# Attention inner step on TensorE: transposes first, mask matmul last

## The chip, the cores and the metric

The kernel runs on one core of a Trainium2 chip, as one launch. The metric is device time in microseconds (us) of that launch, smaller is better. A core has five engines that run their own instruction lists side by side and meet at semaphores: TensorE (matmuls and transposes; weight loads are instructions of their own, shown as PEld beside PE), VectorE (DVE), ScalarE (ACT), GpSimd (POOL) and SyncE (SP, which here issues DMAs).

## The reference

Four layers follow one another on x of shape (2, 2048, 512): a transformer block with adaptive normalization, a domain adapter, a rotation, and a condition-routed feed-forward net. The change lies in the attention of the first. Cut to that:

```
q, k, v = x @ Wq + bq, x @ Wk + bk, x @ Wv + bv       # split into 16 heads of 32
scores = einsum('bhqd,bhkd->bhqk', q / sqrt(32), k) + attention_bias
scores = where(src_mask, -inf, scores)                # bias: (2, 16, 2048, 2048) in fp32
probs  = softmax(scores, axis=-1)
ctx    = einsum('bhqk,bhkd->bhqd', probs, v)
x      = x + (ctx @ Wo + bo)
```

## The kernel before

The program has four phases, each with its own buffers: projections, attention, feed-forward, adapter and routed net. Attention takes 512 tiles of 128 query rows (2 batches, 16 heads, 16 tiles) against 2048 keys, in chunks of 512 keys: 4 chunks to a tile, 2048 chunks in all. Heads outermost, the two batches within a head form one pair of 128 chunks, and TensorE's list is one unrolled pair in a loop over the heads (the first and the last pair stand apart).

A chunk passes through these hands:
- TensorE: the score matmul, q against k (`scores_ahead`, L792 in the list; 128x512, fp32), opens one of two banks `b_s_bank`; the mask matmul (L797; a diagonal of -1e30 in bf16 against the mask in fp8) adds to the same bank and closes it, and raises `qk_done`.
- VectorE: `score` (L640) waits for `qk_done`, adds the bias to the bank, keeps a running minimum, writes `b_scores` in SBUF and raises `scored`, which frees the bank. After a tile's fourth chunk `row_shift` (L645) makes the row's shift.
- ScalarE: the exponential (L706) over half a tile, in place, after the shift.
- TensorE: four transposes of 128x128 fp32 (`turn`) into one of four banks `b_t_bank`, then `transposed` is raised.
- ScalarE: copies the bank to `b_probs` (L713), raises `copied`. GpSimd (L631, three chunks of four) or VectorE (L651, the first of a tile, `split`) makes the low part of the probabilities.
- TensorE: `contexts`: for each of four key blocks a product of V with the top part (L783, 99 columns) and one with the low part (L784, 66 columns), bf16, into `b_o_bank`. After four tiles VectorE scales and sums a group (L658, L660, L667).

The order on TensorE is written out by hand in `step(h, i)`. Step i issues the score and the mask matmul of chunk i + 2 (two banks ahead), the transposes of chunk i - 7 (`T_LAG`) and the products of chunk i - 12 (`PV_LAG`). Each has its waits in front: the score matmul waits until VectorE has done chunk i (`scored`), the transposes for the exponential and for their bank, the products for the low part. In the first 7 steps there are no transposes yet, in the first 12 no products; the last steps have no scores.

For the steps below, in the order in which they stand now: S is the score matmul (L792), T1 and T2 the first two transposes (L795), M the mask matmul (L797), T3 and T4 the other two (L799), then P1, L1 to P4, L4 the products with the top and with the low part (L783, L784).

Of the kernel before, what the change touches and what calls it, by code (L numbers as in the profile page):

```python
# [502 lines left out]
def attention_phase(nc, S, B, io, q2_dram, k2_dram, v_dram, mask8_dram, ctx_dram):  # L503
# [21 lines left out]
    with ExitStack() as ctx:  # L525
# [4 lines left out]
        ident = sb("b_ident", [P, P])  # L530
# [27 lines left out]
        transposed, copied = sem("b_transposed"), sem("b_copied")  # L558
# [175 lines left out]
        @block.tensor  # L734
        def _(pe):

            def scores_ahead(h, i):

                r = i + SB
                b, q, c = r // PER_HEAD % B, r // NCK % NQ, r % NCK  # L740
                if q == 0 and c == 0:
                    pe.wait_ge(head_loaded[b], (h + r // PAIR + 1) * (16 * HEAD_DMAS))
                if isinstance(h, int) and h == 0:
                    if r == NCK:
                        pe.wait_ge(group_mask, 16)
                    if r == U * NCK:
                        pe.wait_ge(mask_loaded[0], 16)
                    if r == PER_HEAD:
                        pe.wait_ge(mask_loaded[1], 16)
                pe.wait_ge(scored, h * PAIR + i + 1)  # L750
                return s_bank[r % SB], qst[b][:, bass.ts(q, P)], kst[b][:, bass.ts(c, BANK)], \
                    mask[b][:, q, bass.ts(c, BANK)]

            def turn(h, i):

                r = i - T_LAG
                w, c = r // NCK % RING, r % NCK
                if c % 2 == 0:
                    pe.wait_ge(exp_done, h * (PAIR // 2) + (r // 2 + 1))
                old = r - TB  # L760
                if not isinstance(h, int) or h * PAIR + old >= 0:
                    pe.wait_ge(copied, h * PAIR + old + 1)
                    if c == 0:
                        pe.wait_ge(dve_low, h * (PAIR // NCK) + (old // NCK + 1))
                return [(t_bank[c][:, k * P:(k + 1) * P], scores[w][:, c * BANK + k * P:c * BANK + (k + 1) * P])
                        for k in range(NB)]

            def contexts(h, i):

                r = i - PV_LAG  # L770
                t, c = r // NCK, r % NCK
                b, u, par = r // PER_HEAD % B, t % U, t % 2
                out = o_bank[t // U % 2][:, u * VP:(u + 1) * VP]
                if u == 0 and c == 0 and (not isinstance(h, int) or h * PAIR + r >= 2 * U * NCK):
                    pe.wait_ge(o_scaled, h * (PAIR // (U * NCK)) + (t // U - 1))
                if c == 0:
                    pe.wait_ge(dve_low, h * (PAIR // NCK) + (t + 1))
                else:
                    pe.wait_ge(pool_low, h * (PAIR // NCK * (NCK - 1)) + (t * (NCK - 1) + c))
                for k in range(NB):  # L780
                    keys = slice(k * P, (k + 1) * P)
                    block_v = vh[b][:, c * NB + k, :]
                    pe.matmul(out, top[par][:, c, keys], block_v, start=(c == 0 and k == 0), stop=False)  # L783
                    last = pe.matmul(out[:, 0:2 * HV], low[par][:, c, keys], block_v[:, 0:2 * HV], start=False,  # L784
                                     stop=(c == NCK - 1 and k == NB - 1))
                last.then_inc(pv_done, 1)

            def step(h, i, scoring=True, turning=True, adding=True):

                if scoring:  # L790
                    s_out, q_in, k_in, m_in = scores_ahead(h, i)
                    pe.matmul(s_out[:, :], q_in, k_in, start=True, stop=False)  # L792
                blocks = turn(h, i) if turning else []
                for out, source in blocks[:2]:
                    pe.transpose(out, source, ident[:, :])  # L795
                if scoring:
                    pe.matmul(s_out[:, :], mask_diag[:, :], m_in, start=False, stop=True).then_inc(qk_done, 1)  # L797
                for out, source in blocks[2:]:
                    last_turn = pe.transpose(out, source, ident[:, :])  # L799
                if turning:  # L800
                    last_turn.then_inc(transposed, 1)
                if adding:
                    contexts(h, i)

            pe.wait_ge(ident_ready, 2)
            pe.wait_ge(head_loaded[0], 16 * HEAD_DMAS)
            pe.wait_ge(first_mask, 16)
            for c in range(SB):
                pe.matmul(s_bank[c][:, :], qst[0][:, 0:P], kst[0][:, bass.ts(c, BANK)], start=True, stop=False)
                pe.matmul(s_bank[c][:, :], mask_diag[:, :], mask[0][:, 0, bass.ts(c, BANK)], start=False, stop=True  # L810
                          ).then_inc(qk_done, 1)
            for i in range(PAIR):
                step(0, i, turning=i >= T_LAG, adding=i >= PV_LAG)
            with pe.Fori(1, H - 1) as h:
                for i in range(PAIR):
                    step(h, i)
            for i in range(PAIR + PV_LAG):
                step(H - 1, i, scoring=i < PAIR - SB, turning=i < PAIR + T_LAG)
# [919 lines left out]
```

## Time and profile before

| what | us |
|---|---|
| median of 3 runs | 4910.45 (4904.9 to 4911.18) |
| the profiled execution, its own time | 4908.67 |
| its span, first to last instruction | 4906.9 |
| TensorE busy in the span | 4577.2 (93%) |
| TensorE weight loads | 3401.5 (69%) |
| VectorE | 2817.5 (57%) |
| ScalarE | 2658.8 (54%) |
| GpSimd | 1955.3 (40%) |
| attention | from 439 to 3099 |

The profile is one execution. Its page gives busy times of the engines, of the span and in 40 slices, the DMA queues, the chain of work that ended last, and the costliest groups of instructions with the idle time before them and what ended it. The other views are queries on the same trace: groups of a stretch, waits, a timeline of single instructions, and busy times by stretch. A matmul's record lasts longer than the time that it keeps the next one from starting, since matmuls are pipelined: what one costs is read from its start to the next one's start. A timeline merges equal neighbours: "x2" is two instructions, from the first one's start.

### The profile page before, as it was taken

How to read it: one execution, taken by the hardware profiler on the slowest of the kernel's cores; microseconds unless marked ns; L12 is line 12 of the kernel's file. 1: busy time of each engine (PE TensorE's matmuls, PEld its weight loads, DVE VectorE, ACT ScalarE, POOL GpSimd, SP SyncE). 2: the span in 40 equal slices, each digit the busy share in tenths (PEclk: the TensorE clock that was granted, in tenths of full speed). 3: DMA queues.
4: the chain of work that ended last, by engine and by line, in shares of the span. 5: the costliest groups of instructions: out<-in, count | busy, mean ns of one | idle time of the engine just before them, and what ended most of it. 6: DMA issues, size and time to landing. Idle time of an engine off the chain costs nothing. (4 is left out here: it accounts for less than half of the span.)

```text
span 4906.9 us, 106856 instructions
## 1 busy us (share of the span) xinstructions
PE 4577.2 (93%) x34800; PEld 3401.5 (69%) x34800; DVE 2817.5 (57%) x7276; ACT 2658.8 (54%) x3791; POOL 1955.3 (40%) x1813
## 2 busy tenths in 40 slices
PE   6886999999999999999999999699999998799998
PEld 5664888888888888888888888555555554344443
DVE  5673777777777777777777777422222222745443
ACT  2333888888888888888888888311111111222221
POOL 2232665565566556655565566300000000222210
PEclk9897999999999999999999999799999999999999
DMA  5768776777677676767676766311111102100000
GB/s 170 221 211 285 262 247 233 236 245 228 240 231 249 229 246 231 249 229 246 225 251 225 248 232 228 118 26 26 26 26 26 26 9 86 56 26 26 26 17 17
DMA packets 273190, 789.16 MB, mean 161 GB/s; under 512 B 85488, under 2 KB 135152, under 8 KB 198512
## 3 DMA queue, kind: packets, MB, share of 16 engines
q1 hardware_dynamic: 248976, 756.61, 46.7%
q10 hardware_dynamic: 23904, 27.66, 1.9%
q8 instruction: 287, 4.70, 0.4%
q14 instruction: 23, 0.19, 0.0%
HBM read 695.72 MB, written 88.47 MB: 160 GB/s over the span
## 5 line engine op out<-in xcount | busy, mean ns | idle before, releaser
L631 POOL TENSOR_TENSOR b_low<-b_probs 128x512 f16<-128x512 f32 x1536 | 1585.2, 1042 | 1089.3 <-ACT b_probs L713 1089.3
L640 DVE CUSTOM_DVE_ANT_0 b_scores<-b_s_bank,b_scores 128x512 f32<-128x512 f32 x2048 | 1408.5, 688 | 671.8 <-PE b_s_bank L797 597.1
L713 ACT ACTIVATE b_probs<-b_t_bank 128x512 f32<-128x512 f32 x2048 | 1215.2, 594 | 477.8 <-PE b_t_bank L799 477.7
L706 ACT ACTIVATE b_scores<-b_scores,b_shift 128x1024 f32<-128x1024 f32 x1024 | 1167.8, 1141 | 19.1 <-DVE b_lifted L645 19.1
L792 PE MATMUL b_s_bank<-b_kst,b_qst 128*128 128x512 f32 x2046 | 985.0, 482 | 44.6 <-issue 30.3
L783 PE MATMUL b_o_bank<-b_vh,b_probs 128*128 128x99 bf16 x8192 | 893.6, 208 | 1.4 <-POOL b_low L631 1.3
L784 PE MATMUL b_o_bank<-b_vh,b_low 128*128 128x66 bf16 x8192 | 865.4, 194 | 0.0
L799 PE MATMUL b_t_bank<-b_ident,b_scores 128*128 128x128 f32 x4096 | 783.8, 273 | 0.0
L795 PE MATMUL b_t_bank<-b_ident,b_scores 128*128 128x128 f32 x4096 | 781.8, 272 | 0.1
L797 PE MATMUL b_s_bank<-b_mask,b_mask_diag 128*128 128x512 fp8e4 x2046 | 779.1, 381 | 0.0
L783 PEld LDWEIGHTS b_o_bank<-b_vh,b_probs 128*128 128x128 bf16 x8192 | 714.9, 98 | 1.7 <-POOL b_low L631 1.7
L799 PEld LDWEIGHTS b_t_bank<-b_ident,b_scores 128*128 128x128 f32 x4096 | 577.2, 141 | 179.9 <-issue 1.8
L784 PEld LDWEIGHTS b_o_bank<-b_vh,b_low 128*128 128x128 f16 x8192 | 667.6, 98 | 23.8 <-issue 0.2
L795 PEld LDWEIGHTS b_t_bank<-b_ident,b_scores 128*128 128x128 f32 x4096 | 572.6, 140 | 145.8 <-issue 1.8
L1093 PE MATMUL c_y_bank<-c_w,c_ff 128*128 128x512 f32 x1024 | 440.9, 592 | 1.6 <-DVE c_ff L1030 1.6
L792 PEld LDWEIGHTS b_s_bank<-b_kst,b_qst 128*128 128x128 f32 x2046 | 390.5, 191 | 49.3 <-issue 32.1
L1123 PE MATMUL c_f_bank<-c_hT,c_w 128*128 128x512 f32 x1536 | 367.1, 402 | 22.8 <-ACT c_hT L1059 22.8
L651 DVE TENSOR_TENSOR b_low<-b_t_bank,b_probs 128x512 f16<-128x512 f32 x512 | 354.2, 692 | 41.6 <-ACT b_probs L713 4.6
L987 POOL TENSOR_TENSOR c_x1b<-c_x,c_b_row 128x512 f32<-128x512 f32 x32 | 43.5, 1390 | 823.7 <-DMA x<-c_x1b 807.7
L1093 PEld LDWEIGHTS c_y_bank<-c_w,c_ff 128*128 128x128 f32 x1024 | 194.5, 190 | 246.4 <-issue 244.4
L1123 PEld LDWEIGHTS c_f_bank<-c_hT,c_w 128*128 128x128 f32 x1536 | 299.6, 196 | 89.0 <-issue 14.0
L1030 DVE SCALAR_TENSOR_TENSOR c_ff<-c_f_bank,c_cols,c_sig 128x512 f32<-128x512 f32 x128 | 96.1, 751 | 275.3 <-ACT c_sig L1069 275.3
(198 smaller groups left out, 4083.5 us busy)
## 6 DMA issues: line engine op xcount, KB each, us to landing
b_scores<-in_fside SPq DMA_DIRECT2D x512, 1024.0 KB, 5.3
b_qst<-q SPq DMA_DIRECT2D x128, 256.0 KB, 8.3
b_kst<-k SPq DMA_DIRECT2D x128, 256.0 KB, 9.0
q<-a_parts SPq DMA_DIRECT2D x32, 512.0 KB, 3.7
k<-a_parts SPq DMA_DIRECT2D x32, 512.0 KB, 10.5
v<-a_v_out ACTq DMA_DIRECT2D x8, 1584.0 KB, 18.1
b_vh<-v SPq DMA_DIRECT2D x32, 396.0 KB, 12.3
xada<-a_xada SPq DMA_DIRECT2D x8, 1024.0 KB, 14.1
```

Source lines behind the costliest of these rows:

```text
L631: pool.tensor_tensor(low[par][:, c, :], probs[par][:, c, :], top[par][:, c, :], ALU.subtract).then_inc(pool_low, 1)
L640: dve.tensor_tensor_reduce(scores[w][:, cols], s_bank[c % SB][:, :], scores[w][:, cols], -1.0, 3.0e38, ALU.add, ALU.min, chunk_min[w % 2][ ...
L706: act.activation(scores[w][:, cols], scores[w][:, cols], ACT.Exp, bias=shift[w][:, 0:1], scale=-1.0).then_inc(exp_done, 1)
L713: act.activation(probs[w % 2][:, c, :], t_bank[c][:, :], ACT.Copy).then_inc(copied, 1)
L783: pe.matmul(out, top[par][:, c, keys], block_v, start=(c == 0 and k == 0), stop=False)
L784: last = pe.matmul(out[:, 0:2 * HV], low[par][:, c, keys], block_v[:, 0:2 * HV], start=False, stop=(c == NCK - 1 and k == NB - 1))
L792: pe.matmul(s_out[:, :], q_in, k_in, start=True, stop=False)
L795: pe.transpose(out, source, ident[:, :])
L797: pe.matmul(s_out[:, :], mask_diag[:, :], m_in, start=False, stop=True).then_inc(qk_done, 1)
L799: last_turn = pe.transpose(out, source, ident[:, :])
L1093: last = pe.matmul(y_bank[s][:, :], ff[:, k, s * P:(s + 1) * P], w2[:, k, :], start=(k == 0), stop=(k == KF - 1))
L1123: out = pe.matmul(f_bank[f % 2][:, :], w1[:, wp, k, f * P:(f + 1) * P], hT[:, hp, k, :], start=(i == 0), stop=(i == len(passes) - 1))
```

## The change

The body of `step` is reordered: all four transposes first, then the score matmul, then the products with V, and the mask matmul last. No instruction is added or removed, no buffer, lag or semaphore changes; each wait stays in front of the same instruction, so it moves with it.

```
             def step(h, i, scoring=True, turning=True, adding=True):

+                blocks = turn(h, i) if turning else []
+                for out, source in blocks:
+                    last_turn = pe.transpose(out, source, ident[:, :])
+                if turning:
+                    last_turn.then_inc(transposed, 1)
                 if scoring:
                     s_out, q_in, k_in, m_in = scores_ahead(h, i)
                     pe.matmul(s_out[:, :], q_in, k_in, start=True, stop=False)
-                blocks = turn(h, i) if turning else []
-                for out, source in blocks[:2]:
-                    pe.transpose(out, source, ident[:, :])
+                if adding:
+                    contexts(h, i)
                 if scoring:
                     pe.matmul(s_out[:, :], mask_diag[:, :], m_in, start=False, stop=True).then_inc(qk_done, 1)
-                for out, source in blocks[2:]:
-                    last_turn = pe.transpose(out, source, ident[:, :])
-                if turning:
-                    last_turn.then_inc(transposed, 1)
-                if adding:
-                    contexts(h, i)
```

TensorE's list of before in the loop over the heads, from the last product of one step to the second product of the next (in brackets the semaphores that an instruction waits for):

```order
L784 MATMUL b_o_bank<-b_vh,b_low 128x66
L792 MATMUL b_s_bank<-b_kst,b_qst 128x512 [waits b_scored]
L795 MATMUL b_t_bank<-b_ident,b_scores 128x128 [waits b_copied]
L795 MATMUL b_t_bank<-b_ident,b_scores 128x128
L797 MATMUL b_s_bank<-b_mask,b_mask_diag 128x512
L799 MATMUL b_t_bank<-b_ident,b_scores 128x128 x2
L783 MATMUL b_o_bank<-b_vh,b_probs 128x99 [waits b_pool_low]
L784 MATMUL b_o_bank<-b_vh,b_low 128x66
```

The same stretch of TensorE's list of the changed kernel, where the score matmul has L797, the mask matmul L801 and all transposes L792:

```order
L784 MATMUL b_o_bank<-b_vh,b_low 128x66
L801 MATMUL b_s_bank<-b_mask,b_mask_diag 128x512
L792 MATMUL b_t_bank<-b_ident,b_scores 128x128 [waits b_copied]
L792 MATMUL b_t_bank<-b_ident,b_scores 128x128 x3
L797 MATMUL b_s_bank<-b_kst,b_qst 128x512 [waits b_scored]
L783 MATMUL b_o_bank<-b_vh,b_probs 128x99 [waits b_pool_low]
L784 MATMUL b_o_bank<-b_vh,b_low 128x66
```

What follows the last product is now the mask matmul in place of the score matmul; the score matmul stands between the fourth transpose and the first product, and the mask matmul is followed by the next step's transposes.

A second place is the start of attention, steps 7 to 9, where TensorE issues transposes but no products yet. Before:

```order
L792 MATMUL b_s_bank<-b_kst,b_qst 128x512 [waits b_scored]
L795 MATMUL b_t_bank<-b_ident,b_scores 128x128 [waits b_exp_done]
L795 MATMUL b_t_bank<-b_ident,b_scores 128x128
L797 MATMUL b_s_bank<-b_mask,b_mask_diag 128x512
L799 MATMUL b_t_bank<-b_ident,b_scores 128x128 x2
L792 MATMUL b_s_bank<-b_kst,b_qst 128x512 [waits b_scored]
```

And in the changed kernel:

```order
L792 MATMUL b_t_bank<-b_ident,b_scores 128x128 [waits b_exp_done]
L792 MATMUL b_t_bank<-b_ident,b_scores 128x128 x3
L797 MATMUL b_s_bank<-b_kst,b_qst 128x512 [waits b_scored]
L801 MATMUL b_s_bank<-b_mask,b_mask_diag 128x512
L792 MATMUL b_t_bank<-b_ident,b_scores 128x128 x4
L797 MATMUL b_s_bank<-b_kst,b_qst 128x512 [waits b_scored]
```

In the list of before a score matmul already follows a fourth transpose there, across the border of two steps; in the new list it does so in every step. The lists of VectorE, ScalarE, GpSimd and SyncE are the same as before but for line numbers.

## Rows read from the trace of the kernel before

**Rows 1.** Stretches: us, busy (count) per engine, granted clock, DMA share, GB/s; attention.
```profile
439.00:3099.00 2660.00, 2614.28 (x28668) 2257.66 (x28668) 1960.11 (x6015) 2175.44 (x3072) 1585.20 (x1536) 0.99 0.71 238
```
**Rows 2.** Groups of attention: shapes, count | busy us, mean ns | idle us before.
```profile
L792 PE MATMUL b_s_bank<-b_kst,b_qst 128*128 128x512 f32 x2046 | 985.0, 482 | 44.6 <-issue 30.3 <-DMA b_mask<-mask 12.9 <-DVE b_chunk_min L640 1.2
...
L784 PEld LDWEIGHTS b_o_bank<-b_vh,b_low 128*128 128x128 f16 x8192 | 667.6, 98 | 23.8 <-issue 0.2
...
L795 PEld LDWEIGHTS b_t_bank<-b_ident,b_scores 128*128 128x128 f32 x4096 | 572.6, 140 | 145.8 <-issue 1.8 <-ACT b_scores L706 0.3
...
L797 PEld LDWEIGHTS b_s_bank<-b_mask,b_mask_diag 128*128 128x128 bf16 x2046 | 199.1, 97 | 2.6 <-issue 2.6
```
**Rows 3.** Timeline (start us, duration us, what), one step on TensorE in mid-attention.
```profile
1500.72 0.19 PEld L792 LDWEIGHTS b_s_bank<-b_kst,b_qst 128*128 128x128 f32 x1
1500.74 0.48 PE L792 MATMUL b_s_bank<-b_kst,b_qst 128*128 128x512 f32 x1
...
1501.06 0.38 PE L795 MATMUL b_t_bank<-b_ident,b_scores 128*128 128x128 f32 x2
...
1501.28 0.38 PE L797 MATMUL b_s_bank<-b_mask,b_mask_diag 128*128 128x512 fp8e4 x1
1501.28 0.36 PEld L799 LDWEIGHTS b_t_bank<-b_ident,b_scores 128*128 128x128 f32 x2
...
1501.49 0.38 PE L799 MATMUL b_t_bank<-b_ident,b_scores 128*128 128x128 f32 x2
...
1501.71 0.21 PE L783 MATMUL b_o_bank<-b_vh,b_probs 128*128 128x99 bf16 x1
...
1501.75 0.19 PE L784 MATMUL b_o_bank<-b_vh,b_low 128*128 128x66 bf16 x1
...
1501.78 0.21 PE L783 MATMUL b_o_bank<-b_vh,b_probs 128*128 128x99 bf16 x1
...
1501.98 0.20 PE L784 MATMUL b_o_bank<-b_vh,b_low 128*128 128x66 bf16 x1
...
1502.01 0.48 PE L792 MATMUL b_s_bank<-b_kst,b_qst 128*128 128x512 f32 x1
```
**Rows 4.** Timeline, TensorE in the first steps, without products.
```profile
455.22 0.38 PE L799 MATMUL b_t_bank<-b_ident,b_scores 128*128 128x128 f32 x2
455.33 0.19 PEld L792 LDWEIGHTS b_s_bank<-b_kst,b_qst 128*128 128x128 f32 x1
...
455.68 0.38 PE L795 MATMUL b_t_bank<-b_ident,b_scores 128*128 128x128 f32 x2
```
**Rows 5.** Timeline, TensorE in the last steps, without scores.
```profile
3087.71 0.20 PE L784 MATMUL b_o_bank<-b_vh,b_low 128*128 128x66 bf16 x1
...
3087.99 0.38 PE L799 MATMUL b_t_bank<-b_ident,b_scores 128*128 128x128 f32 x2
```
**Rows 6.** Timeline of VectorE, score passes: behind a mask matmul, and around two groups.
```profile
1499.45 0.68 DVE L640 CUSTOM_DVE_ANT_0 b_scores<-b_s_bank,b_scores 128x512 f32<-128x512 f32 x1
...
1500.86 0.69 DVE L640 CUSTOM_DVE_ANT_0 b_scores<-b_s_bank,b_scores 128x512 f32<-128x512 f32 x1
...
1501.85 0.69 DVE L640 CUSTOM_DVE_ANT_0 b_scores<-b_s_bank,b_scores 128x512 f32<-128x512 f32 x1 [0.29 <-PE b_s_bank L797]
...
1517.05 0.69 DVE L640 CUSTOM_DVE_ANT_0 b_scores<-b_s_bank,b_scores 128x512 f32<-128x512 f32 x1 [0.57 <-PE b_s_bank L797]
...
1518.43 0.68 DVE L640 CUSTOM_DVE_ANT_0 b_scores<-b_s_bank,b_scores 128x512 f32<-128x512 f32 x1
...
1519.73 0.68 DVE L640 CUSTOM_DVE_ANT_0 b_scores<-b_s_bank,b_scores 128x512 f32<-128x512 f32 x1
...
1521.33 0.69 DVE L640 CUSTOM_DVE_ANT_0 b_scores<-b_s_bank,b_scores 128x512 f32<-128x512 f32 x1 [0.19 <-issue]
```
**Rows 7.** Timeline, first steps: VectorE's pass ends, a score matmul's load starts.
```profile
449.95 0.08 DVE L640 DVE_READ_ACCUMULATOR2_ANT b_chunk_min<- 128x1 f32 x1
450.08 0.29 PEld L792 LDWEIGHTS b_s_bank<-b_kst,b_qst 128*128 128x128 f32 x1 [0.56 <-DVE b_chunk_min L640]
```

## The prediction

> Names as in the section on the kernel: a step issues S (scores), T1 to T4 (transposes), M (mask), and four pairs P, L (products with V). Times in us.
>
> **What bounds the kernel now.** I read the busy times by stretch first. Attention holds 2660 of the 4906.9 of the span, and in it TensorE is busy for 2614, at a granted clock of 0.99 (the level of 2.4 GHz); ScalarE has 2175, VectorE 1960, GpSimd 1585, and the DMA engines stand at 0.71 [rows 1]. Busy need not mean paced, so the groups of that stretch come next: before its 2046 score matmuls TensorE stood idle for only 44.6 in all, 30.3 of it "issue" (the 15 turns of the loops) and 1.2 for VectorE [rows 2]. So nobody is waited for: a step lasts as long as TensorE's own fourteen loads and matmuls need. The timeline of one step then tells what each of them costs, read from the start of one to the start of the next [rows 3]:
> - S's weight load starts with the last L, at 1500.72, and T1 starts at 1501.06: 0.34 for L4 and S together, though S's record starts 0.02 behind L4. The load has only L4 to hide behind, and S has to stand until it is in.
> - T1 and T2, to M: 0.22, so 0.11 each. M to T3: 0.21. T3 and T4, to P1: 0.22.
> - P1 to L4: 0.27, of which an L takes 0.03 (1501.75 to 1501.78).
> Sum 0.34 + 0.22 + 0.21 + 0.22 + 0.27 = 1.26; from S to S it is 1.27.
>
> **What the change does to that sum.** It adds and removes nothing: the same 14 matmuls and loads, the same waits on the same instructions' semaphores, and no DMA moves. What changes is who stands ahead of whom. Four neighbourhoods are new.
> 1. T4 ahead of S. The trace has this pair: in the first steps, where no products run yet, S follows T4 directly. T3 starts at 455.22, S's load at 455.33 (with T4), the matmul behind S at 455.68 [rows 4]; there are two such places without a wait, and both give 0.46 for T3, T4 and S. T3 alone is 0.11, so T4 and S together take 0.35, where L4 and S took 0.34. The load of S hides 0.11 of T4 as readily as 0.03 of L4.
> 2. S ahead of P1 in place of T1: counted as the same, since P's load (98 ns, against T's 140) is the shorter one and S covers both.
> 3. L4 ahead of M. M's load is a bf16 one of 97 ns, P's and L's are 98 [rows 2], and those fit behind an L in 0.03. I take 0.03. The trace doesn't show this pair. Its bounds are: not below 0.03, the L itself; above, what other loads make of that place: a transpose's load behind L4 makes 0.06 (L4 3087.71, then T1 and T2 until 3087.99, so 0.28 where 0.22 and an L are 0.25) [rows 5], S's load makes 0.34 less S's own 0.21, so 0.13. Mask load and product load are of one type and size, so I stay at the low end.
> 4. M ahead of T1: as M ahead of T3 now, 0.21.
> New step: T1 and T2 0.22, T3, T4 and S 0.46, P1 to L4 0.27, L4 to M 0.03, M to T1 0.21: 1.19. Less 1.26 that is 0.07; by the covers it is 0.11 less 0.03, so 0.08. I take 0.075. All steps but the first 12 have products, so 2046 less 12 is 2034 steps: 2034 x 0.075 = 152.6 off.
>
> **What is late next.** The wait that the move touches is S's, for VectorE's pass over the chunk two before it (two score banks). Now M starts 0.54 behind S, and S's load two steps on comes at 2 x 1.27 less 0.02: the round has 1.98. After it, M starts at 0.98 of a step (0.22 + 0.46 + 0.27 + 0.03) and S's load at 0.33 (with T4) two steps on: 2 x 1.19 + 0.33 - 0.98 = 1.73. The round needs M's 0.38, then 0.19 until VectorE starts (M ends at 1501.66, the pass starts at 1501.85), the pass of 0.69, and 0.05 until the load starts (the pass ends at 450.03, the load starts at 450.08) [rows 3, 6, 7]: 1.31. So 0.42 is spare in a plain chunk. Once in sixteen chunks VectorE also scales and sums a group, and there the chain of its starts decides [rows 6]. The chunk with a split: 1517.05 to 1518.43, 1.38. The one with the scaling: to 1519.73, 1.30. The one with the sum: to 1521.33, 1.60, where VectorE's own loop turns, and 1.41 where it doesn't (1499.45 to 1500.86). Against a step of 1.19 its lateness behind M's end goes from 0.19 to 0.38, to 0.49, and to 0.90 or 0.71. The round then needs 0.38 + 0.90 + 0.69 + 0.05 = 2.02 or 1.83, and has 1.73: TensorE stands for 0.29 or 0.10. One chunk on it has caught up. Of the 128 groups (512 tiles, four to a group), 64 pay 0.10; of the other 64, the 16 at the end of a turn of TensorE's loop (every eighth group) find TensorE standing anyway, and 48 pay 0.29: 6.4 + 13.9 = 20.3 back.
>
> The other waits have more room. The exponential that frees a row for its transposes follows an evacuation, and that follows the transposes four steps earlier; it has idle time to spare, since ScalarE's 2175 would have 2527 (2660 less 132). VectorE's 1960 and GpSimd's 1585 fit there too, and the DMA share goes from 0.71 to 0.75. Behind S's longer waits stand P, L and M of the step, and behind them everything; that is why its 20.3 is counted in full. SP's loads wait for the transposes, which come earlier in the step; nothing is queued differently there.
>
> Sum, against the profiled execution's own 4908.67 (span 4906.9): 4908.67 - 152.6 + 20.3 = 4776.4. The median of the runs shown is 4910.45, so 1.8 more: 4778.
>
> **A rule against it.** The loads beside running matmuls show that order can matter: T3's load starts at 1501.28, with M, and T3 starts 0.21 later, no later than M alone needs [rows 3]. The Trainium skill, page "TensorE: Matmul & The Clock Gate", Part 3, under what overlaps and what doesn't, says that a weight load runs beside a matmul in flight only where their row groups differ. All here use all rows, so by that rule each load would stand in the open, in any order, and the step would stay as it is; the trace does not agree.
>
> **The rivals.**
> - No change, about 4909: S's load can't use T4 either, and S costs what it costs wherever it stands. For it: the record of S starts 0.02 to 0.03 behind the matmul ahead of it in both places, so a record of S alone doesn't show where it truly starts. Against it: the 0.46 of [rows 4], which would be 0.53. By the rule above the time would come out here too. Chance 0.04.
> - Slower, one mechanism: M's load lies in the open behind L4, as S's does now. At S's price L4 to M is 0.13, the step 1.29, and VectorE has time enough: 0.03 x 2034 = 61 more, 4970. It decides from L4 to M of about 0.10 (0.03 + 0.075). For it: the place is the very one in which S's load lies open. Against it: 97 ns against S's, and the eight like it that fit. Chance 0.05.
> - The same at a transpose's price, 0.06: 0.03 x 2034 = 61 less gained, 4839. Chance 0.08.
> - VectorE free of charge: its chain of starts proves shorter by the 0.1 to 0.3 that is missing (the rows don't tell whether the split in it waits for ScalarE now), and the whole 0.075 to 0.08 arrives: 4910 - 153 to 163, so 4747 to 4757. Chance 0.13.
> - VectorE dearer: a pass that starts late loses more than one wait, or the passes stretch as TensorE's writes come closer; twice to three times 20.3: 4798 to 4819. Chance 0.10.
>
> **How the numbers follow.** The forecast, 4760 to 4797 around 4778, has 0.60. A measurement of this kernel can tell about 0.2%, 10 us, from no change. Faster by more than that: 0.60 + 0.08 + 0.13 + 0.10 = 0.91; same 0.04; slower 0.05. For 8 in 10 the range takes in both VectorE cases, from 4745 to 4825, and leaves out the transposes' price, no change and slower.
>
> **What would show it.** Right: S to S 1.19 in quiet steps; S's load starting with T4 and P1 0.35 behind T4's start; L4 to M 0.03; the score matmul waiting for VectorE's pass once in sixteen steps, by 0.1 to 0.3, some 20 in all; ScalarE and GpSimd as idle per step as before less 0.075. Wrong: L4 to M above 0.05 (then neighbourhood 3), T4 to P1 near 0.45 (then 1), idle time before S far above 0.3 or in every row (then VectorE is the pace), or a granted clock below 1.00 in attention, which would make each term longer and which nothing in the trace points to.

## The result: half of the gain arrives

The changed kernel takes 4837.56 us (median of 4 runs, 4835.69 to 4840.81) against 4907.67 (4899.62 to 4911.18) for the kernel before on the same chip: a ratio of 0.9864, interval 0.9851 to 0.9876. It is faster by 70, where 132 was forecast, and it lies outside the range on its slow side. In the profiled execution attention, from its first score matmul to its last, shrank by 65.2 (2650.4 to 2585.2), so nearly all of the difference is there.

The profile after: the span and busy times, then the groups of attention (busy us, mean ns, idle us before, what ended it).

```profile
span 4839.0 us, 106856 instructions
...
PE 4474.0 (92%) x34800; PEld 3172.9 (66%) x34800; DVE 2773.4 (57%) x7276; ACT 2657.1 (55%) x3791; POOL 1954.1 (40%) x1813
...
L792 PE MATMUL b_t_bank<-b_ident,b_scores 128*128 128x128 f32 x8192 | 1245.6, 275 | 67.4 <-issue 67.4
...
L797 PE MATMUL b_s_bank<-b_kst,b_qst 128*128 128x512 f32 x2046 | 990.5, 484 | 14.9 <-DMA b_mask<-mask 13.4
...
L783 PEld LDWEIGHTS b_o_bank<-b_vh,b_probs 128*128 128x128 bf16 x8192 | 644.1, 98 | 317.2 <-issue 225.5
```

A stretch answering to [rows 1], shorter by the 65 (us, busy and count per engine, granted clock, DMA share, GB/s):

```profile
439.00:3033.00 2594.00, 2510.71 (x28668) 2028.43 (x28668) 1917.62 (x6014) 2173.88 (x3072) 1577.22 (x1536) 0.98 0.73 244
```

Two things to see against [rows 1, 2]. The idle "issue" time at the turn of TensorE's loop, 30.3 before the score matmuls in the kernel before, is now 67.4 before the transposes, which stand first in the loop now; both sums stand at the loop's 13 turns, not 15 as the prediction counts. And the loads of the products with the top part show 225.5 of "issue" that no row of before had. The rest is as forecast: no wait for VectorE of any size stands before the score matmul, and ScalarE and GpSimd are as busy as they were.

One step on TensorE after the change, loads and matmuls, to be read from start to start like [rows 3]:

```profile
1500.43 0.19 PE L784 MATMUL b_o_bank<-b_vh,b_low 128*128 128x66 bf16 x1
...
1500.46 0.38 PE L801 MATMUL b_s_bank<-b_mask,b_mask_diag 128*128 128x512 fp8e4 x1
...
1500.68 0.60 PE L792 MATMUL b_t_bank<-b_ident,b_scores 128*128 128x128 f32 x4
...
1501.01 0.19 PEld L797 LDWEIGHTS b_s_bank<-b_kst,b_qst 128*128 128x128 f32 x1
...
1501.03 0.47 PE L797 MATMUL b_s_bank<-b_kst,b_qst 128*128 128x512 f32 x1
1501.35 0.10 PEld L783 LDWEIGHTS b_o_bank<-b_vh,b_probs 128*128 128x128 bf16 x1
1501.35 0.22 PE L783 MATMUL b_o_bank<-b_vh,b_probs 128*128 128x99 bf16 x1
...
1501.41 0.19 PE L784 MATMUL b_o_bank<-b_vh,b_low 128*128 128x66 bf16 x1
```

L4 to M is 0.03, M to T1 0.22, the first three transposes 0.33, T4 and S, to P1's start, 0.34 by these rounded starts. Over all quiet steps (those away from the turns of the loop) the median from S to S is 1.207, where it was 1.267 and where 1.19 was forecast. P1's load starts at 1501.35, 0.34 after S's load, and not before S has gone through; P1 starts with it, and L1 comes 0.06 later, where P to L is 0.04 in [rows 3].

Two questions were left, then: the 0.015 by which a step is longer than forecast, and the turns of the loop.

### The profile page after: what moved, and what is told of

Read it like the earlier page. It is cut to its first block and busy times, and to the rows that moved or that the text cites. A ratio compares the mean times of both kernels' runs of the same rounds, so it can differ in the third digit from the quotient of the medians.

```text
span 4839.0 us, 106856 instructions
## 1 busy us (share of the span) xinstructions
PE 4474.0 (92%) x34800; PEld 3172.9 (66%) x34800; DVE 2773.4 (57%) x7276; ACT 2657.1 (55%) x3791; POOL 1954.1 (40%) x1813
## 5 line engine op out<-in xcount | busy, mean ns | idle before, releaser
L792 PE MATMUL b_t_bank<-b_ident,b_scores 128*128 128x128 f32 x8192 | 1245.6, 275 | 67.4 <-issue 67.4
L792 PEld LDWEIGHTS b_t_bank<-b_ident,b_scores 128*128 128x128 f32 x8192 | 1035.1, 142 | 226.8 <-issue 75.6
L797 PE MATMUL b_s_bank<-b_kst,b_qst 128*128 128x512 f32 x2046 | 990.5, 484 | 14.9 <-DMA b_mask<-mask 13.4
L783 PE MATMUL b_o_bank<-b_vh,b_probs 128*128 128x99 bf16 x8192 | 920.6, 211 | 1.2 <-POOL b_low L631 1.2
L783 PEld LDWEIGHTS b_o_bank<-b_vh,b_probs 128*128 128x128 bf16 x8192 | 644.1, 98 | 317.2 <-issue 225.5
L801 PE MATMUL b_s_bank<-b_mask,b_mask_diag 128*128 128x512 fp8e4 x2046 | 783.4, 383 | 0.0
L797 PEld LDWEIGHTS b_s_bank<-b_kst,b_qst 128*128 128x128 f32 x2046 | 394.2, 193 | 18.9 <-DMA b_mask<-mask 14.1
L999 DVE TENSOR_TENSOR c_x1b<-c_y_bank,c_x1b 128x512 f32<-128x512 f32 x32 | 22.1, 692 | 391.3 <-PE c_y_bank L1091 391.3
L1067 ACT ACTIVATE c_sig<-c_f_bank,c_b_sig 128x512 f32<-128x512 f32 x128 | 88.3, 690 | 265.1 <-PE c_f_bank L1121 265.1
```

## Experiments on the turn of the loop

TensorE's loop over the heads has 14 rounds and so 13 turns. Around a turn (18 steps), what goes beyond quiet steps is 3.28 on the mean before and 7.54 after: 4.26 x 13 = 55. The turn after the change, TensorE and the issue of SyncE's bias load (start, duration, what, idle before):

```profile
1247.29 0.33 SPq L599 DMA_DIRECT2D b_scores<-in_fside  x1
...
1248.64 0.38 PE L801 MATMUL b_s_bank<-b_mask,b_mask_diag 128*128 128x512 fp8e4 x1
...
1254.22 1.11 PE L792 MATMUL b_t_bank<-b_ident,b_scores 128*128 128x128 f32 x4 [5.20 <-issue]
1254.98 0.77 PE L797 MATMUL b_s_bank<-b_kst,b_qst 128*128 128x512 f32 x1
```

And in the kernel before:

```profile
1270.83 0.33 SPq L599 DMA_DIRECT2D b_scores<-in_fside  x1
...
1274.73 0.49 PE L792 MATMUL b_s_bank<-b_kst,b_qst 128*128 128x512 f32 x1 [2.58 <-issue]
```

The branch that turns the loop (count; duration in ns, least, median, most; first and last start), after the change:

```profile
L812 PEldq COMPARE_BRANCH  x14: 83/6140/6425, 761.2 to 2869.3; - x14
```

and before:

```profile
L814 PEldq COMPARE_BRANCH  x14: 83/3612/3909, 774.5 to 2926.7; - x14
```

The branch itself became longer, by 2.5. The DMA engines were read around it. In the turn above the branch starts at 1247.87, 0.58 behind the issue of the bias tile's 1 MB load. Here are two stretches of that turn by queue (packets, MB, share of 16 engines), first 1249.5 to 1251.5, then 1251.5 to 1253:

```profile
q1 hardware_dynamic: 107, 0.79, 94.5%
...
q8 instruction: 1, 0.02, 4.0%
q1 hardware_dynamic: 6, 0.00, 0.2%
```

This packet of instructions (16 KB), the first behind the branch, starts 3.9 after the branch's start, when the bias tile's packets are through. In the kernel before the bias load is issued 0.15 behind the branch's start (1270.83 against 1270.68), the instruction packet starts 1.0 after that start, and the bias tile comes after it. The two changed sides because the bias load waits for `transposed` of a tile, and the change put the four transposes at the head of the step.

**Theory A**: the turn became dear because the bias load now goes ahead of the loop's instruction fetch. The rival is that it became dear by what stands at the loop's border on TensorE. SyncE's wait tells them apart, since it can be moved by a chunk without touching TensorE's list:

```
-                        wait_apart(sp, transposed, (hd * NQ + q + 1) * NCK, sp_gate)
+                        wait_apart(sp, transposed, (hd * NQ + q + 1) * NCK + 1, sp_gate)
```

**The changed kernel with the bias load one chunk later:**

> The changed kernel, with SyncE's load of the next bias tile waiting for one transposed chunk more, so that it is issued about 1.2 us later. Theory A: at each of the 13 turns of TensorE's loop the fetch of its instructions queues behind a bias tile that was issued 0.6 us before the branch; a turn costs 7.2 us there against 3.3 in the kernel before. Issued 0.6 us behind the branch the tile comes after the fetch: branch record back from 6.1 to 3.4 to 4.0 us, 13 x 3.9 = 51 off, about 4787. Rival: the longer turn comes from where the loop's first and last instructions lie in the code; then the branch stays at 6.1 and the time at 4838. The quiet step stays at 1.207 in both.

4784.96 (4782.22 to 4787.66), ratio 0.9758 (0.9742 to 0.9774). The step is the same 1.207, the load is issued 0.62 behind the branch, the fetch starts 1.0 behind it, and the excess of a turn is 3.37, that of before. The branch in this kernel:

```profile
L812 PEldq COMPARE_BRANCH  x14: 83/3375/3935, 758.7 to 2812.5; - x14
```

and TensorE's waits between 480 and 2950 (us in total, times, longest):

```profile
PE b_t_bank L792 <- issue: 33.4, 13, 3.0
```

**The kernel before with the bias load three chunks later**, so that it goes out 1.0 ahead of the branch (`+ 3` in place of `+ 1`; TensorE's order is that of before):

> The kernel before, order untouched, with SyncE's bias load waiting for three transposed chunks more (3.8 us later), so that the tile of the row before it is issued about 1.2 us ahead of the branch. Theory A: its packets now stand ahead of the instruction fetch, the branch takes 5.5 to 6.2 instead of 3.4 to 3.9, and 13 turns cost 2 to 4 us more each: 4935 to 4960. Rival (code layout): nothing changes at the turns, 4908. The quiet step stays at 1.267.

4948.27 (4942.09 to 4950.64), ratio 1.0088 (1.0071 to 1.0105). Its step stays at 1.267, and its turn costs 6.78:

```profile
L814 PEldq COMPARE_BRANCH  x14: 82/5771/6104, 770.9 to 2968.2; - x14
```

**The kernel before with the load one chunk later**, a control: there the load goes out behind the branch in any case (1.41 instead of 0.15):

> Control: the kernel before, with the bias load one transposed chunk later. Its tile was issued 0.1 us behind the branch already; 1.3 us behind it nothing changes at the turns: 4907, branch 3.4 to 3.9. Rival: loading the bias later is of use by itself, then some 50 less.

4908.83 (4894.69 to 4913.45), ratio 0.9997 (0.9987 to 1.0008), a turn at 3.53. So a later load is worth nothing by itself. What counts is on which side of the branch it goes out, and the order on TensorE matters only through that. Theory A holds; it is shown for the changed kernel and for the one before, in both directions. What the branch waits for shows in the traces too: in every one of the 13 turns of all eleven kernels it ends 2.3 to 2.9 after that instruction packet starts, whether the packet starts 1.0 behind the branch's start or 3.5 to 4.0 (medians). That the packets of one load keep the instruction packet waiting is the reading that fits (94.5% of the DMA engines in use, the fetch right behind); the experiments moved the load as a whole.

Of the 4.26 by which a turn became dearer, 2.85 is idle time (67.4 less 30.3, by 13); the rest goes with the clock behind it. The steps that follow the turn above, in the changed kernel (columns as in [rows 1], granted clock third from the end):

```profile
1253.90:1261.00 7.10, 6.78 (x59) 5.55 (x60) 2.27 (x8) 3.52 (x6) 3.12 (x3) 0.76 0.17 21
```

and in the changed kernel with the later load:

```profile
1235.84:1243.00 7.16, 7.16 (x84) 5.86 (x85) 4.17 (x13) 5.20 (x8) 3.69 (x4) 1.00 0.37 129
```

After 5.2 idle the clock is 0.76 on the mean of this stretch: the first steps run at the level of 1.2 GHz, each about 1.1 longer. After 2.4 it stays at 1.00 here. Such slow steps, one or two behind the turn's own, stand in all 13 turns of the changed kernel, in 6 of the kernel before, in 4 with the later load and in 8 of the control. A turn of the short kind can have them too, then.

## Experiments on what follows the score matmul

**Theory B**: a product's load (bf16) doesn't start until a score matmul ahead of it has gone through, while a transpose's load does. So P1 behind S costs 0.018 more (S to P1 0.322 for 0.316, P1 to L1 0.056 for 0.044, medians). The rival is that S itself is what has a price, wherever it stands. To tell them apart, T4 goes between S and P1:

```
-                for out, source in blocks:
-                    last_turn = pe.transpose(out, source, ident[:, :])
+                for out, source in blocks[:3]:
+                    pe.transpose(out, source, ident[:, :])
...
                     pe.matmul(s_out[:, :], q_in, k_in, start=True, stop=False)
+                for out, source in blocks[3:]:
+                    pe.transpose(out, source, ident[:, :]).then_inc(transposed, 1)
```

> Order: three transposes, score, fourth transpose, products, mask. Theory B: in the changed kernel the first product's bf16 weight load doesn't start until the score matmul has streamed, which makes score to product 0.322 and the first product 0.056 where score to transpose was 0.316 and a first product 0.044. With a transpose behind the score matmul again, its fp32 load runs beside it: quiet step 1.188 to 1.190, 18 ns x 2034 = 37 off: 4800, with turns as dear as in the changed kernel. Rival: what follows the score matmul doesn't matter, the step stays at 1.207 and the time at 4838.

4813.6 (4808.94 to 4816.94), ratio 0.9814 (0.9797 to 0.983). One step of it; the score matmul is L795, T4 is L797:

```profile
1500.71 0.19 PEld L795 LDWEIGHTS b_s_bank<-b_kst,b_qst 128*128 128x128 f32 x1
1500.85 0.14 PEld L797 LDWEIGHTS b_t_bank<-b_ident,b_scores 128*128 128x128 f32 x1
1501.06 0.10 PEld L783 LDWEIGHTS b_o_bank<-b_vh,b_probs 128*128 128x128 bf16 x1
1501.17 0.10 PEld L784 LDWEIGHTS b_o_bank<-b_vh,b_low 128*128 128x128 f16 x1
```

T4's load starts at 1500.85, 0.14 after S's, while S runs; P1's load then starts with T4. P1's load at 1501.06 and L1's at 1501.17 no longer wait. The quiet step is 1.188, 0.019 less than after the change: what follows S matters, as Theory B has it. The time is dearer than expected by some 14, and the waits of TensorE's loads tell why:

```profile
PEld b_s_bank L795 <- DVE b_chunk_min L640: 10.1, 48, 0.3
```

That is the wait for VectorE's pass, at 48 places and up to 0.3 long. The prediction had it, with 48 waits of 0.29 among its terms; the changed kernel doesn't show it, and at a step of 1.188 it is there. The mean step is 1.197, 9 ns above the median, some 19 in all.

**The mask matmul directly behind the score matmul**, ahead of the products, puts another bf16 load in P1's place:

```
                     pe.matmul(s_out[:, :], q_in, k_in, start=True, stop=False)
-                if adding:
-                    contexts(h, i)
-                if scoring:
                     pe.matmul(s_out[:, :], mask_diag[:, :], m_in, start=False, stop=True).then_inc(qk_done, 1)
+                if adding:
+                    contexts(h, i)
```

> Order: four transposes, score, mask, products: the transposes together, but the mask matmul not last. If the gain per step is all the cover that the fourth transpose gives to the score's load, this step differs from the changed kernel's only by the transposes' load behind the last product (0.064 in place of 0.030, as in the last steps of the kernel before): 1.229 to 1.241, so 0.026 to 0.038 under 1.267, 53 to 77 off, plus turns: 4831 to 4855 with turns as before, 4882 to 4906 with the dear ones. Rival: the mask matmul's place behind the products is what pays; then the step is near 1.267 and the time 4900 or more.

4893.63 (4889.2 to 4896.9), ratio 0.9974 (0.9963 to 0.9985), with a step of 1.238 (not 1.267, so M's place behind the products isn't the whole gain) and a turn of 7.08. The waits of its loads:

```profile
PEld b_s_bank L799 <- issue: 225.6, 1431, 0.3
```

M's load stands behind S as P1's did, in nearly the same number of places (the changed kernel has 217.6 in 1384 between the same times; the view counts idle time above 0.15 alone, and the median is 0.34 behind S's load in both). M waits for no semaphore, and T1, which waits for `copied`, isn't late behind S in the kernel before, so it isn't P1's own wait that holds its load back. And T1 behind L4 costs 0.03 more here, as [rows 5] had it. Its step gains 0.029 x 2034 = 59, and its turns (7.08 for 3.28) give 49 of that back.

The loads that do start beside S are fp32 and belong to transposes; which of the two matters, these orders can't tell. The feed-forward phase of the kernel before can: its fp32 matmuls of 128x512, with ordinary fp32 loads, run in a row (`c_f_bank`, 12 to a bank).

```profile
3542.81 3.56 PE L1123 MATMUL c_f_bank<-c_hT,c_w 128*128 128x512 f32 x15
3542.82 3.36 PEld L1123 LDWEIGHTS c_f_bank<-c_hT,c_w 128*128 128x128 f32 x15
```

Fifteen in 3.56, the last lasting 0.39: 0.227 from one to the next, too little for a load of 0.19 ahead of each, so these loads run beside the matmuls. A load needn't be a transpose's, then. That the type decides is the reading that is left; no fp32 matmul of this program but S has a bf16 load behind it, so it isn't shown for others.

## Experiments on a better order, and both causes at once

If S's load costs nothing beside M, the mask matmul can open the bank and the score matmul close it, with transposes next (the first 12 steps keep score, then mask):

```
+                blocks = turn(h, i) if turning else []
+                for out, source in blocks:
+                    last_turn = pe.transpose(out, source, ident[:, :])
...
+                    contexts(h, i, ...)
...
+                    pe.matmul(s_out[:, :], mask_diag[:, :], m_in, start=True, stop=False)
+                    pe.matmul(s_out[:, :], q_in, k_in, start=False, stop=True).then_inc(qk_done, 1)
```

> Order: four transposes, products, mask, score: the mask matmul opens the bank and the score matmul closes it (the wait for VectorE stands before the last pair of products; the first 12 steps keep score, then mask). Theory B: the score's load (0.135) hides wholly behind the mask matmul's 0.216, the transposes' load behind the score. Terms: four transposes 0.436, products 0.272, last product to mask 0.030, mask to score 0.216, score to transpose 0.210 to 0.215: 1.164 to 1.169, 0.098 to 0.103 under before. 2034 x 0.1 = 203 off, and with the dear turns of the changed kernel 13 x 4.2 = 55 back: 4750 to 4765. Rival: the score's load can't start under the fp8 mask matmul, the score costs 0.34 again, step 1.29, slower than before.

4805.57 (4800.34 to 4810.83), ratio 0.9795 (0.9779 to 0.9812). The step is 1.187, where 1.164 to 1.169 was expected: a miss of some 0.02, and 0.02 x 2034 = 41 of the 41 to 56 that the time misses. With the later bias load as well:

> The same with the bias load one transposed chunk later. Theory A: turns as in the kernel before, 3.3 us each: 4907 - 203 = 4695 to 4710, the fastest of all. Rival (turns depend on the code's layout): as the run without it.

4750.95 (4740.11 to 4758.37), ratio 0.9673 (0.9655 to 0.9691): the fastest of all, and again later than expected, by the same 0.02 a step and by turns of 4.25 where 3.3 was expected (0.95 x 13 = 12). The step (1.186), with the mask matmul L802, the score matmul L803 and the transposes L794:

```profile
1501.03 0.38 PE L802 MATMUL b_s_bank<-b_mask,b_mask_diag 128*128 128x512 fp8e4 x1
1501.03 0.19 PEld L803 LDWEIGHTS b_s_bank<-b_kst,b_qst 128*128 128x128 f32 x1
1501.06 0.58 PE L803 MATMUL b_s_bank<-b_kst,b_qst 128*128 128x512 f32 x1
1501.25 0.59 PEld L794 LDWEIGHTS b_t_bank<-b_ident,b_scores 128*128 128x128 f32 x4
1501.48 0.60 PE L794 MATMUL b_t_bank<-b_ident,b_scores 128*128 128x128 f32 x4
1501.91 0.21 PE L785 MATMUL b_o_bank<-b_vh,b_probs 128*128 128x99 bf16 x1
```

M and S together take 0.45; M alone is 0.216, so S takes 0.234 with its load covered by M, and about 0.21 had been put down (0.344 from the start of S's load to the next matmul, less the 0.135 after which T's load starts). **Theory C**: this 0.02 belongs to S directly behind M, which writes the same bank. Then T1 between the two should take it away, and give it back as an uncovered piece of S's load (a load of 0.135 behind a transpose of 0.109). The later bias load stays in:

```
                     pe.matmul(s_out[:, :], mask_diag[:, :], m_in, start=True, stop=False)
+                for out, source in blocks[:1]:
+                    pe.transpose(out, source, ident[:, :])
                     pe.matmul(s_out[:, :], q_in, k_in, start=False, stop=True).then_inc(qk_done, 1)
+                for out, source in blocks[1:]:
```

> Order: products, mask (opens the bank), one transpose, score (closes it), three transposes; bias load one chunk later. In the run with the score right behind the mask matmul the two took 0.450 until the next transpose, where 0.426 was expected. Theory C: the score streams 0.02 longer because it adds to the bank that the matmul ahead of it still writes; with a transpose between them it takes 0.21 again: first transpose to second 0.345, quiet step 1.188 to 1.192. Rival D: a score matmul that adds to a bank takes 0.23 wherever it stands: 0.365 to 0.370, quiet step 1.210. By C about 4755 to 4775, by D about 4800.

4774.13 (4769.03 to 4778.02), ratio 0.9739 (0.9723 to 0.9756), step 1.188. T1 is L800, the other transposes L808:

```profile
1500.69 0.38 PE L797 MATMUL b_s_bank<-b_mask,b_mask_diag 128*128 128x512 fp8e4 x1
1500.91 0.27 PE L800 MATMUL b_t_bank<-b_ident,b_scores 128*128 128x128 f32 x1
1500.93 0.48 PE L802 MATMUL b_s_bank<-b_kst,b_qst 128*128 128x512 f32 x1
1501.25 0.49 PE L808 MATMUL b_t_bank<-b_ident,b_scores 128*128 128x128 f32 x3
```

T1 and S take 0.34, as T3 and S do in the order with three transposes ahead. This agrees with Theory C, and rules out D if S's load takes 0.135. But a plain price of 0.234 for S and a load of 0.11 give the same sum (0.109 + 0.234 = 0.343), and they give the 0.34 of the kernel before as well. What speaks against that reading is where the next load starts. Behind S it starts 0.135 after S's load in the kernel before and here, and 0.217 after it, when M is through, where S stands directly behind M; from there to the next matmul it is 0.208, and 0.232 behind M (medians). If that load marks the start of S itself, S is 0.024 longer behind M.

The shared bank isn't shown to be the reason. The fp32 matmuls of the feed-forward phase, with loads covered, take the same 0.227 within a bank and where the bank changes, so a covered fp32 matmul can cost more than 0.21 with neither a shared bank nor a change of type. Theory C stays open.

Last, three transposes ahead of the score matmul together with the later bias load, for the two causes in one kernel:

> Three transposes, score, fourth transpose, products, mask, with the bias load one transposed chunk later. It adds the two effects: quiet step 1.188, waits for VectorE as in the run without the shift (some 9 ns per step, 19 in all), turns at 3.4 us in place of 7.4: 4814 - 13 x 4.0 = 4762. If the two weren't independent (VectorE late because of the turns), 4745 to 4750.

4773.71 (4772.8 to 4774.89), ratio 0.9727 (0.9711 to 0.9743). From the changed kernel's 4837.56 it is 64 less, where the two alone gave 53 (later load) and 24 (T4 behind S), 77 together. Its turn is 4.29 where 3.37 was had with the later load alone: 0.92 x 13 = 12, and that is the missing part. Its idle time hardly differs:

```profile
PE b_t_bank L792 <- issue: 34.9, 13, 3.0
```

That is 2.7 a turn for 2.6. But the granted clock falls to the level of 1.2 GHz behind 11 of its 13 turns, and behind 4 with the later load alone. Why it falls more often in this order stays open.

## Why the prediction was half right

**What held.** TensorE bounds attention, and its step is what the order on TensorE makes it. Of the four new neighbourhoods three cost what was put down (medians): T4 and S 0.350 to P1's start (0.35 forecast), L4 to M 0.030 (0.03), M to T1 0.216 (0.21). The slower rival (M's load in the open behind L4) is out, so is the transposes' price of 0.06 there: 4839 was its time, and the measured 4837.56 is close to it for other reasons. "No change" is out too. The rule of the Trainium skill that was weighed (page "TensorE: Matmul & The Clock Gate", Part 3, a load runs beside a matmul only where row groups differ) would have left the step at 1.267; the step fell by 0.06, and T4's load in the three-transposes order ran beside S.

**The step that failed first** is neighbourhood 2, "counted as the same". It argued that P's load is shorter than T's and that S covers both. Behind S a bf16 load isn't covered at all: it starts when S has gone through. A step is 0.018 longer for it (not the whole 0.10 of the load's record), 0.018 x 2034 = 37. Length was the wrong thing to compare. A row of the kernel before showed it, in the first steps, where M's load follows S's with nothing between:

```profile
450.08 0.29 PEld L792 LDWEIGHTS b_s_bank<-b_kst,b_qst 128*128 128x128 f32 x1 [0.56 <-DVE b_chunk_min L640]
...
450.68 0.15 PEld L797 LDWEIGHTS b_s_bank<-b_mask,b_mask_diag 128*128 128x128 bf16 x1 [0.31 <-issue]
```

M's load is of one type and size with P's, and it starts 0.60 after S's load and not beside S (the granted clock is 0.50 there, the level of 1.2 GHz, so each time is longer than in mid-attention). The prediction read these first steps for what stands ahead of S [rows 4] and not for what stands behind it. Against the forecast's 0.075 a step the kernel gained 1.267 - 1.207 = 0.060, so 0.015 x 2034 = 30.5 is missing (the other 0.003 was a rounding on the safe side).

**The second** is the sentence that SyncE's loads come earlier "and nothing is queued differently there". The list of SyncE is the same, but its loads share the DMA engines with the instruction fetch of TensorE's loop, and the bias load moved from 0.15 behind the branch to 0.58 ahead of it. The turns were counted at the price of before: 30.3 idle [rows 2], and no sum for what becomes of them. They cost 55 more. This is the largest term, and it was put at nothing on the strength of that sentence alone. The order on TensorE matters for it only by when `transposed` is raised. The prediction also held that nothing in the trace pointed to a granted clock below 1.00. Its own 0.99 [rows 1] did: the clock had fallen behind 6 of the 13 turns already.

**A term that was mis-sized** is VectorE's 20.3. In the changed kernel about 2.4 of it can be seen (mean step 1.2082 less the median 1.207, x 2034). Two things differed: the step is 1.207 and not 1.19, so VectorE's lateness grows more slowly, and a chunk with a split takes 1.22 and not the 1.38 of [rows 6], since in the kernel before its split stood waiting for ScalarE's copy, and earlier transposes bring the copy earlier. The idle time before that split is now:

```profile
L651 DVE TENSOR_TENSOR b_low<-b_t_bank,b_probs 128x512 f16<-128x512 f32 x512 | 351.2, 686 | 3.6 <-ACT b_probs L713 3.6
```

Before:

```profile
L651 DVE TENSOR_TENSOR b_low<-b_t_bank,b_probs 128x512 f16<-128x512 f32 x512 | 354.2, 692 | 41.6 <-ACT b_probs L713 4.6
```

The rival "VectorE free of charge" named this doubt, and on this one term it was right. Where the step does reach 1.188, the 48 waits are there, at a price of some 19, so the size of the term is close for the step that the prediction expected.

**The sum.** Forecast -132.3 (-152.6 + 20.3). Measured in attention -65.2. The difference of 67 is 30.5 (step) - 18 (VectorE) + 55 (turns) = 67.5. The profiled medians agree: with the turn put right the changed kernel is at 4784.96, 7 above the forecast of 4778, but by two errors that largely cancel each other (30.5 and -18), so the step's forecast was not borne out.

## What to carry to other kernels

When weight loads set the pace, price each new neighbourhood from both sides, what stands ahead of a matmul and what load comes behind it, and look for rows where a rare pair already occurs (first and last steps of a pipeline). A moved semaphore moves the DMAs that wait for it, and where a loop's instructions are fetched through the same DMA engines, a megabyte going out just ahead of the branch makes every turn longer: after reordering, read the branch's duration and the issue beside it. The fastest kernel of these runs puts the mask matmul first in its bank with the score matmul closing it, and lets the bias load wait one chunk more: 4750.95, 0.9673 of before.

## What the runs showed of the hardware

- At a turn of TensorE's loop the branch waits for a 16 KB packet of instructions that comes through the DMA engines: it ends 2.3 to 2.9 after that packet starts, in all eleven kernels. Behind a 1 MB load that goes out 0.3 to 1.0 ahead of the branch, the branch is 5.8 to 6.3 long instead of 3.4 to 3.6 (medians, five kernels against six).
- A bf16 load doesn't start beside the fp32 score matmul (0.34 after S's load, P1's and M's alike); an fp32 transpose's load does, 0.14 after S's. Ordinary fp32 loads run beside fp32 matmuls in the feed-forward phase (0.227 a matmul).
- The score matmul directly behind the mask matmul takes 0.234, and 0.208 behind a transpose if the next load marks its start. The cause is open.
- TensorE's granted clock fell to the level of 1.2 GHz behind all 13 turns in the five kernels in which it had stood idle for 4.5 to 5.5 at a turn (means). In the six in which it had stood for 2.3 to 2.7, it fell behind 4 to 12 of 13.
